# Row sums spread by three bf16 matmul terms, and key transposes placed over two heads

## The edit

`ones_sq` becomes bf16. The float `accm` is spread as three bf16 terms, whose matmuls add up in one PSUM bank: the upper half of each float of `accm`, read in place at a step of two; the upper half of what is left (`recip` is used as scratch); and the rest, written to `ctxn`. VectorE makes the last two with two subtractions in the next head. The spreading moves from tile 12 to tile 18, and in the last stage from the fifth to the seventh output tile. `FILL` is rearranged. Of the four key transposes of every fourth head, the fourth moves to the head after.

```diff
-T_DEN = 12
+T_DEN = 18
 FILL = [1] * 64
-for _t, _n in ((2, 3), (3, 3), (5, 0), (6, 0), (12, 0), (13, 4), (24, 0), (34, 0), (44, 0), (54, 0)):
+for _t in (5, 6, 18, *range(24, 60, 4)):
+    FILL[_t] = 0
+for _t, _n in ((1, 2), (2, 3), (3, 4), (19, 6), (20, 2)):
     FILL[_t] = _n
-FILL_LAST = FILL[:38] + [0] * 26
+FILL_LAST = [n if sum(FILL[:t + 1]) <= 40 else 0 for t, n in enumerate(FILL)]
...
-    ones_sq = sb("ones_sq", [128, 128], F32)
+    ones_sq = sb("ones_sq", [128, 128], BF16)
...
+    a_hi = accm[:, :].bitcast(BF16).rearrange("p (s q) -> p q s", q=2)[:, 1]
+    a_mid = recip[:, :].bitcast(BF16).rearrange("p (s q) -> p q s", q=2)[:, 1]
...
         def spread_sums(j):
             i = DEN[j]
-            t.wait_ge(s_ac, 16 * j + 16)
-            t.matmul(p_sc[i % 2][:, 0:512], ones_sq[:, :], accm[:, 0:512],
-                     start=True, stop=True)._wait_ge(s_ex, i - 1)
-            t.matmul(p_sc[i % 2][:, 512:1024], ones_sq[:, :], accm[:, 512:1024],
-                     start=True, stop=True).then_inc(s_sc, 1)
+            t.wait_ge(s_lo, j + 1)
+            t.wait_ge(s_ex, i - 1)
+            for half in range(2):
+                a, b = half * 512, (half + 1) * 512
+                t.matmul(p_sc[i % 2][:, a:b], ones_sq[:, :], a_hi[:, a:b],
+                         start=True, stop=False)
+                t.matmul(p_sc[i % 2][:, a:b], ones_sq[:, :], a_mid[:, a:b],
+                         start=False, stop=False)
+                mm = t.matmul(p_sc[i % 2][:, a:b], ones_sq[:, :], ctxn[j % 2][:, a:b],
+                              start=False, stop=True)
+            mm.then_inc(s_sc, 1)
...
-                        spread_sums(31)
                         t.wait_ge(s_um, 6)
                     elif pos == 6:
+                        spread_sums(31)
                         t.wait_ge(s_ex, DEN[31] + 1)
...
+        def split_r1(j):
+            v.tensor_sub(recip[:, :], accm[:, :], a_hi)._wait_ge(s_ac, 16 * j + 16).then_inc(s_r1, 1)
+
+        def split_lo(j):
+            if j >= 2:
+                v.wait_ge(s_sp[j % 2], 16 * (j // 2))
+            v.tensor_sub(ctxn[j % 2][:, :], recip[:, :], a_mid
+                         )._wait_ge(s_r1, j + 1).then_inc(s_lo, 1)
...
+                if g == 1 and j > 0:
+                    split_r1(j - 1)
+                if g == 2 and j > 0:
+                    split_lo(j - 1)
...
-                if j % 4 == 3 and j < 31 and g in (1, 6, 10, 14):
-                    transpose_k(j // 4 + 1, g // 4)
-                if g == 5 and j > 0:
+                if j % 4 == 3 and j < 31 and g in (1, 9, 14):
+                    transpose_k(j // 4 + 1, (1, 9, 14).index(g))
+                if j % 4 == 0 and j > 0 and g == 4:
+                    transpose_k(j // 4, 3)
+                if g == 7 and j > 0:
                     normalise(j - 1)
                 if j < 31:
-                    if g == (2 if j > 0 else 9):
+                    if g == (3 if j > 0 else 9):
                         rotate(j + 1, 0)
...
+        split_r1(31)
+        split_lo(31)
         normalise(31)
```

More of the change, by code:

```diff
@@ L89, in build @@
     s_sp = [sem(f"s_sp{i}") for i in range(2)]
+    s_r1, s_lo = sem("s_r1"), sem("s_lo")
     s_gt, s_gv, s_um, s_cl = sem("s_gt"), sem("s_gv"), sem("s_um"), sem("s_cl")
@@ L309, in tensor_program @@
                     threshold_transpose()
-                if j == 31 and tt == 58:
+                if j == 31 and tt == 61:
                     threshold_spread()
@@ L386, in reciprocal_sums @@
             s.activation(p, p, AF.Ln)._wait_ge(s_sc, i + 1).then_inc(s_ln, 1)
-            if j >= 1:
-                s.wait_ge(s_nm, j)
             s.activation(recip[:, :], p, AF.Exp, scale=-1.0
@@ L508, in accumulate @@
                          )._wait_ge(s_pr, 8 + 16 * j + g + 1).then_inc(s_ac, 1)
+        def split_r1(j):
[5 more added lines that the diff above has]
+                         )._wait_ge(s_r1, j + 1).then_inc(s_lo, 1)
         def normalise(j):
             v.wait_ge(s_ex, DEN[j] + 1)
-            if j >= 2:
-                v.wait_ge(s_sp[j % 2], 16 * (j // 2))
             v.tensor_mul(ctxn[j % 2][:, :], raw[:, :], recip[:, :]
@@ L550, in vector_program @@
                         rotate(j + 1, 1)
-                elif g == 2:
+                elif g == 3:
                     take_gates(0)
@@ L691, in sync_program @@
                 place_k(h + 1, 0)
+            if j % 4 == 0 and j > 0:
+                place_k(h, 3)
             if j > 0:
@@ L694, in sync_program @@
             if new:
-                for c in range(1, 4):
+                for c in range(1, 3):
                     sy.wait_ge(s_sc, TILE[j, 16 * c + 15] + 1)
```

## The computation

```python
xn = layernorm(x)                              # x: 2 x 4096 rows of 4096
q = rope(xn @ Wq)                              # 32 heads of 128
K, V = gather(kv_cache, block_table)           # 8 kv heads, 8192 keys
attn = softmax(q @ K.T / sqrt(128))            # each row divided by its sum
x = x + (attn @ V) @ Wo + xn @ W.T + b + lora(xn)
```

## Baseline

| What | Value |
|---|---|
| time, median of 3 runs | 3316.47 us (3315.58 to 3318.19) |
| profiled execution | 3317.19 us, span 3315.6 us (core 3), cores 3312.5 to 3315.6 us |
| granted clock of TensorE, mean of each core | 0.993 to 0.999 |
| busy: TensorE, ScalarE, VectorE | 98%, 67%, 64% of the span |
| spacing of bf16 matmuls of 512 columns in the attention stage | 0.216 us |
| one head of the attention stage | about 72.0 us |
| ScalarE, `ex` (1024 columns) | 1.025 us each, 64 a head |
| VectorE, `acc` sum / `pair` sum | 2.285 us / 1.222 us each, 15 of each a head |
| VectorE, key transpose | 1.240 us each, 4 in every fourth head |
| VectorE waits longest for ScalarE, in `pair` | 3.0 us |
| last head: TensorE waits for `accm` | 2.1 us |

### Profiler output for the unedited kernel

The page is one execution under the profiler, slowest core; times in us unless marked ns, Lnnn a source line. Parts: engine busy times, 40 slices in busy tenths (PEclk is TensorE's granted clock), DMA queues, the critical chain, the costliest instruction groups (busy, mean ns, idle before and its releaser), DMA issues.

```text
span 3315.6 us, 36833 instructions; the slowest of 8 cores (3312.5 to 3315.6 us)
## 1 busy us (share of the span) xinstructions
PE 3240.7 (98%) x14897; PEld 1457.5 (44%) x14897; DVE 2131.5 (64%) x1588; ACT 2213.8 (67%) x2229; POOL 172.2 (5%) x173
## 2 busy tenths in 40 slices
PE   4999999999999999999999999999999999999999
PEld 3444444444444444444444444444344444444444
DVE  6688888888888888888888888888801100110111
ACT  6799999999999999999999999999700000000000
POOL 0000100100010010001001000100000000000000
PEclk9999999999999999999999999999999999999999
DMA  9500511330142133014203302400376646655662
GB/s 257 87 17 17 80 32 29 52 57 17 20 79 35 23 54 55 17 33 67 42 17 55 54 16 39 70 20 17 54 185 130 130 72 125 130 115 93 131 125 57
DMA packets 182305, 224.29 MB, mean 68 GB/s; under 512 B 136688, under 2 KB 137336, under 8 KB 167288
## 3 DMA queue, kind: packets, MB, share of 16 engines
q0 software_dynamic: 23824, 135.80, 24.9%
q1 hardware_dynamic: 158312, 86.14, 9.7%
HBM read 316.78 MB, written 25.17 MB: 103 GB/s over the span
## 4 chain that ended last, share of the span: by engine, by line
PE 92%; ACT 5%; DVE 1%; issue 1%; DMA 0%; SPq 0%; DVEq 0%
PE p_sc L343 13%; PE p_sc L240 13%; PE p_ctx L255 13%; PE p_ctx L253 13%; PE p_sc L243 13%; PE p_q L208 12%; PE p_q L343 7%; PE p_ctx L343 7%; ACT ex L406 1%; ACT raw L381 1%; ACT recip L389 1%; ACT p_sc L386 1%; PE p_sc L263 1%; PE p_sc L261 1%; DVE st L424 0%
## 5 line engine op out<-in xcount | busy, mean ns | idle before, releaser
L406 ACT ACTIVATE ex<-p_sc 128x1024 bf16<-128x1024 f32 x2048 | 2067.3, 1025 | 115.4 <-PE p_sc L243 33.1
L507 DVE TENSOR_TENSOR acc<-acc,pair 128x2048 f32<-128x2048 f32 x480 | 1096.9, 2285 | 3.3
L240 PE MATMUL p_sc<-qt,KT 128*128 128x512 bf16 x2048 | 778.7, 380 | 22.4 <-ACT recip L389 13.3
L536 DVE TENSOR_TENSOR pair<-ex 128x2048 bf16<-128x2048 bf16 x480 | 586.4, 1222 | 300.9 <-ACT ex L406 294.7
L243 PE MATMUL p_sc<-qt,KT 128*128 128x512 bf16 x2048 | 777.9, 380 | 0.0
L253 PE MATMUL p_ctx<-ex,V 128*128 128x512 bf16 x2048 | 777.1, 379 | 0.3 <-ACT ex L406 0.3
L255 PE MATMUL p_ctx<-ex,V 128*128 128x512 bf16 x2048 | 777.1, 379 | 0.0
L208 PE MATMUL p_q<-xnT,wq_t 128*128 128x512 bf16 x2112 | 766.5, 380 | 0.2 <-DVE t L449 0.2
L569 DVE TENSOR_TENSOR KT<-p_sc,xin 128x512 f32<-128x512 f32 x32 | 22.1, 692 | 657.1 <-PE p_sc L343 655.6
L240 PEld LDWEIGHTS p_sc<-qt,KT 128*128 128x128 bf16 x2048 | 200.3, 98 | 299.3 <-ACT ex L406 38.9
L208 PEld LDWEIGHTS p_q<-xnT,wq_t 128*128 128x128 bf16 x2112 | 206.9, 98 | 250.1 <-issue 2.1
(11 more groups left out here) (105 smaller groups left out, 1761.4 us busy)
## 6 DMA issues: line engine op xcount, KB each, us to landing
wq_t<-wq POOLq DMA_DIRECT2D x33, 1024.0 KB, 9.7
xr<-x SPq DMA_DIRECT2D x16, 1024.0 KB, 10.7
xin<-x SPq DMA_DIRECT2D x64, 256.0 KB, 10.7
out<-KT SPq DMA_DIRECT2D x64, 256.0 KB, 10.5
KT<-ktr SPq DMA_DIRECT2D x480, 32.0 KB
wq_t<-wf POOLq DMA_DIRECT2D x13, 1024.0 KB, 9.9
V<-wo POOLq DMA_DIRECT2D x13, 1024.0 KB, 10.8
wq_t<-wo POOLq DMA_DIRECT2D x13, 1024.0 KB, 10.7
```

Source lines behind the costliest of these rows:

```text
L240: m0 = t.matmul(p_sc[i % 2][:, 0:512], kt, q[:, 0:512], start=True, stop=True)
L406: s.activation(ex[:, e:e + R], p_sc[i % 2][:, :], AF.Exp, scale=ISQ)._wait_ge(s_sc, i + 1).then_inc(s_ex, 1)
L507: v.tensor_add(acc[:, :], acc[:, :], pair[g % 3][:, :])._wait_ge(s_pr, 8 + 16 * j + g + 1).then_inc(s_ac, 1)
L536: v.tensor_add(pair[g % 3][:, :], e01, e23)._wait_ge(s_ex, TILE[j, 4 * g + 3] + 1).then_inc(s_pr, 1)
```

## Timing with the edit

New time over old: 0.9919, so faster.

The changed kernel takes 0.9919 of the time of the kernel before (95% interval 0.9899 to 0.9939). Its quickest two runs took 3290.31 us each, the undisturbed ones of the kernel before 3315.58 to 3318.19 us.

A forecast was written before the change was run, and what follows sets the result against it. TensorE, busy 98% of the span, was taken to set the end. Savings of 13 us (spreading), 13 us (reciprocal wait) and 6 us (head's start) make 32 us; less 4 us for new waits, 3316.5 - 28 = 3288 us, range 3279 to 3304.

The forecast's parts named there:

- Six bf16 matmuls take 1.30 us instead of 1.71 for the float ones: Spreading of the row sums on TensorE: 0.41 us saved a head, 13 us over 31 heads, if strided reads run full rate.
- The wait of 0.43 us for the reciprocal goes: TensorE's wait after the spreading: ten matmuls now stand before it instead of eight, so it should go, 13 us.
- the 0.2 us at the head's start: TensorE's loss to ScalarE at each head's start: two more projections stand ahead, so most should go, 6 us at best.
- The subtractions cost VectorE 2.45 us a head: VectorE, attention heads: two subtractions and spread transposes add 2.45 us; last term ready some 2 us early, so none shows.
- The tail gains nothing net: Last stage: later spreading uncovers Ln and Exp, some 2.5 us, but removes the 2.1 us wait for the sum.
- 4 us off for waits that the new order makes: Allowance over the whole kernel: 4 us taken off the 32 us saving for new waits, none of them named.
- The way to a slower time, VectorE late with the last term in every head: Attention heads: fuller VectorE delivers about 1.5 us late, adding 46 us against 32 saved; any slower result got 0.07.
- 3311 us with strided reads at half rate: Spreading on TensorE: half-rate reads make it 2.16 us and shrink the gain to about 5 us; no chance of its own.
- 3330 us with a late VectorE: Time forecast if VectorE delivers the last term late in every head; any slower result got 0.07.

## Review

### Why the prediction was right, and where it was not

The forecast was 3288 us, in a range of 3279 to 3304; measured were 3290 us in the quickest runs and a ratio of 0.9919 (0.9899 to 0.9939). The direction and the size were right, but that the size came so close is luck: the saving was 5 us larger than forecast, 37 instead of 32 us, and the loss 6.6 us larger, 10.6 instead of 4 us.

**The main cause.** A head of the attention stage went from 71.77 to 70.57 us. Of these 1.20 us, 0.81 come from the new order of the projection matmuls, which removes two waits of TensorE, and 0.39 from the three bf16 terms. Each was run without the other, both with the spreading at tile 18: with the order and float spreading a head took 70.96 us, with the terms and the old order 71.38 us. Over 31 heads that is 37 us, and the core that loses least besides (1.1 us) ends at 3276.7 us. The slowest of the undisturbed cores, at 3289.2 us, loses 10.6 us by waiting for transposed keys.

- *Six bf16 matmuls take 1.30 us instead of 1.71 for the float ones, 0.41 us a head.* Right: the spreading holds TensorE for 1.33 us, and the terms were worth 0.39 us a head. Reads at a step of two cost nothing that matters, 0.22 us a matmul.
- *The wait of 0.43 us for the reciprocal goes, and the 0.2 us at the head's start: 13 us and at best 6 us.* The mechanism was right and the term was too small: 0.81 us a head, 25 us in all instead of 19. The profile's idle time starts when the record of the last matmul ends, 0.38 us after its start, but the next could have started after 0.216 us. Measured from start to start, the two waits were empty places of 0.59 and 0.37 us. Of their sum of 0.96 us, 0.16 us are left at the spreading.
- *The subtractions cost VectorE 2.45 us a head, and the last term is ready some 2 us before TensorE asks.* Right: in the first 31 spreadings of core 6 it was ready 2.17 us earlier. The load was put a little high: durations of overlapping records had been added up. A plain head kept VectorE busy for 61.1 us, not 63, and the fullest head of the changed kernel for 65.3 us, not 69.
- *The tail gains nothing net.* Right in kind, and it loses a little: TensorE waits 0.7 us for the last term and 2.25 us for the reciprocal, where it waited 2.1 us for the sum.
- *4 us off for waits that the new order makes.* This is the step that failed: on the slowest core it was 10.6 us, and I had not named the wait. The fourth key chunk is transposed in the head where it is needed. Its placing, 16 small transfers, now ends just when a projection that runs in that head, earlier by the new order, ends and so releases a weight slab and two key gathers. The last two of the 16 transfers land after 15.1 and 16.6 instead of 2 us, and TensorE stops up to 3.4 us at tile 48, where that chunk is first read, and then works for a while at 0.43 us a matmul. With those loads held back by 3.5 us the latest transfer landed after 2.6 us, the wait was gone and the kernel took 3281.75 us, a ratio of 0.9893 (0.9871 to 0.9916); the intervals of the two ratios overlap, so it is the traces that show it: no core waits for keys there.
- *The way to a slower time, VectorE late with the last term in every head,* did not come. VectorE even holds all four key transposes in one head. With them put back the kernel took 3299.88 us in one run, but by a queue: the placing of keys stood behind the context store, and VectorE stood up to 10.4 us before the next transpose. With the normalisation earlier as well, that fell to at most 2.3 us, and the quickest run took 3281.54 us.
- *The slower outcomes, 3311 us with strided reads at half rate and 3330 us with a late VectorE.* Neither came. Both sums leave out the 4 us that the forecast takes off; with them they are 3315 and 3334 us.

The transposes spread over two heads are therefore not what made the kernel faster. They go around one queue, and pay for that with the other wait.

### What to carry to other kernels

Read an empty place of a pipelined engine from start to start, less the usual spacing, and not from the idle time in the record's bracket: here the brackets showed 0.63 us of the 0.96 us that stood empty in each head, since a matmul's record is longer (0.38 us) than the spacing of two (0.216 us). When work is moved, look at what the same change lets start earlier on the DMA queues, and put bulk loads that have time behind the small transfers that have none; one wait in GpSimd's program took all of TensorE's waits for keys away, and the time went from 3290.3 to 3281.8 us. And when an in-order queue carries unlike jobs, moving the producer of the first delays all behind it: here a placing of keys that stood behind a store began 6.3 us after the transpose that it was to empty.

### What the runs showed of the hardware

Small transfers of 32 KB that land in 2.0 us in the median took up to 16.6 us beside a load of 1 MB and two gathers, with the DMA engines busy for 0.74 to 1.01 of the time; the reader waits for the last of the 16. With the loads begun 3.5 us later the latest took 2.6 us.

After a stall with an idle time of 3.20 us TensorE went on at 0.43 us a matmul, with a granted clock of 0.50, the 1.2 GHz level, and the head lost 4.66 us for 3.36 us of empty place. In the run with the loads held back, core 3 stood idle for 2.50 us in head 24 and also went on at 0.43 us; that one head took 74.9 us. An idle time of 1.94 us in head 16 of core 6 in the changed kernel, an empty place of 2.10 us, cost 2.10 us and no more. But the length of the stall alone does not tell which it will be. With float spreading and the new order, core 1 stood idle for 3.32 us and core 0 for 2.36 us, and both went on at full pace; with all four key transposes back in one head, core 4 fell to the lower level after 2.08 us. The stretches behind the stalls of 3.32 us and of 2.08 us (us, busy of PE, PEld, DVE, ACT, POOL, granted clock, DMA share, GB/s):

```profile
436.60:440.00 3.40, 3.31 (x16) 1.57 (x17) 3.31 (x5) 2.68 (x3) 0.00 (x0) 1.00 0.00 0
...
373.80:377.00 3.20, 3.15 (x8) 1.16 (x9) 3.14 (x5) 2.06 (x3) 0.00 (x0) 0.54 0.35 52
```
